# Chunk 0 of a two-layer feature-cross kernel: two unsplit halves of 512 columns with a program of its own, and twelve matmuls ahead of its first products

### What is the reference?

```python
# batch 1024, 32 fields, dim 64, float32
e = stack([tbl_f[ids[:, f]] for f in range(32)], axis=1)      # 1024 x 32 x 64
x0 = h = e
for i in (0, 1):                                              # W0: 128 x (32*32), W1: 128 x (64*32)
    z = einsum('bhd,bmd->bhmd', h, x0).reshape(batch, -1, dim)
    out = relu(einsum('bcd,oc->bod', z, W[i]) + b[i][None, :, None])
    if i == 0:
        h = out[:, :64, :]
        finals.append(out[:, 64:, :])
    else:
        finals.append(out)
z = sum(concatenate(finals, axis=1), axis=-1)                 # 1024 x 192
h = relu(concatenate([z, dense_ctx], axis=1) @ W_top1 + b_top1)
h = relu(h @ W_top2 + b_top2)
y = h @ W_top3
```

### What does the change do?

Chunk 0 gets code of its own. Its work is done in two halves of 512 columns, all of it in float32 without `high` and `low` parts, with weights that lie staged, and with six half-width slots in three of the four `whole` buffers. Its stores are waited for by halves; ScalarE's queue issues the loads of the second front pair, the sync queue the others. On VectorE and TensorE, 16 of its 20 half pairs come first, then layer 0 of chunk 1, the last four half pairs, and layer 0 of chunk 2; the loop then starts with layer 1 of chunk 1. TensorE does not wait for the low weights before chunk 0, and runs twelve float32 matmuls on loaded weights, into `acc1`, ahead of the first products. The table base moves to ScalarE's queue, and the load of the dense features behind the loop. Counts of the semaphores are shifted to match (left out below).

```diff
-EARLY = 2
+HALVES0 = 2
+HALF = COLS // HALVES0
+FIRST = [(h, ("l0", j)) for h in range(HALVES0) for j in range(2)]
+FIRST += [(h, u) for us in (L1[:4], L1[4:]) for h in range(HALVES0) for u in us]
+FIRST_SLOTS = 6
+WARM = 12
...
-        order = [(0, u) for u in L0]
-        for k in range(CHUNKS):
-            order += [(k, u) for u in L1[:EARLY]]
-            order += [(1, u) for u in L0] if k == 0 else []
-            order += [(k, u) for u in L1[EARLY:]]
+        order = [(1, u) for u in L0] + [(2, u) for u in L0]
+        for k in range(1, CHUNKS):
+            order += [(k, u) for u in L1]
...
+        def first(h, unit):
+            return FIRST.index((h, unit)) + 1
+
+        def half(h):
+            return slice(h * HALF, (h + 1) * HALF)
+
+        def first_slot(h, unit):
+            n = (first(h, unit) - 1) % FIRST_SLOTS
+            return whole[n // HALVES0][:, :, half(n % HALVES0)]
+
+        def first_weights(unit, e):
+            if unit[0] == "l0":
+                return w0_stage[:, unit[1] * PAIR + e, :]
+            if (unit, e) in WHOLE:
+                return w1_sb[:, WHOLE.index((unit, e)), :]
+            return w1_stage[:, CUT.index((unit, e)), :]
...
+        def twice(c):
+            return x_dram[bass.ds(number(c), 1), :, :, :].rearrange("a r f n -> (a r f) n")
+
+        def first_shifts(g, lo, hi, h):
+            src = twice((0, 0))[GROUPS * lo + g + 1:GROUPS * lo + g + 1 + FIELDS, half(h)]
+            return bass.AP(src.tensor, src.offset, [[COLS, FIELDS], [GROUPS * COLS, hi - lo], [1, HALF]])
...
-            low_part((0, 0), ("l0", 1))
+            rows((1, 1))
+            low_part((0, 1), ("l0", 1))
+            gather((1, 1))
+            pool.wait_ge(dve_low_made, count(dve_lows, (1, 0), ("l0", 0)))
+            low_part((1, 0), ("l0", 1))
...
             store((0, 0))
-            wait_stored((0, 0))
-            load_x4((0, 0))
-            load_front((0, 0), 0)
-            load_front((0, 0), 1)
+            for h in range(HALVES0):
+                sp.wait_ge(first_stored[h], 16 * GROUPS // HALVES0)
+                for g in range(GROUPS):
+                    rows = slice(g * FIELDS, (g + 1) * FIELDS)
+                    sp.dma_start(x4[rows, half(h)], twice((0, 0))[0:FIELDS, half(h)]).then_inc(first_x4_in[h], 16)
+                for g in range(GROUPS):
+                    rows = slice(g * FIELDS, (g + 1) * FIELDS)
+                    sp.dma_start(front[0][rows, 0:PAIR, half(h)], first_shifts(g, 0, PAIR, h))\
+                        .then_inc(first_front0_in[h], 16)
             store((0, 1))
-            load_back((0, 0))
+            for h in range(HALVES0):
+                for g in range(GROUPS):
+                    rows = slice(g * FIELDS, (g + 1) * FIELDS)
+                    sp.dma_start(back[rows, :, half(h)], first_shifts(g, FRONT, SHIFTS, h))\
+                        .then_inc(first_back_in[h], 16)
             wait_stored((0, 1))
-            sp.wait_ge(unit_made, count(pairs, (0, 0), ("l0", 1)))
-            sp.wait_ge(squares_made, 1)
+            sp.wait_ge(first_made, first(1, ("l0", 1)))
+            sp.wait_ge(first_squares_made, HALVES0)
             load_x4((0, 1))
             load_front((0, 1), 0)
             load_front((0, 1), 1)
             store((1, 0))
+            sp.wait_ge(first_made, first(1, ("a", 1)))
+            sp.wait_ge(unit_made, count(pairs, (0, 1), ("l0", 1)))
+            sp.wait_ge(squares_made, 1)
+            wait_stored((1, 0))
+            load_x4((1, 0))
+            load_front((1, 0), 0)
+            load_front((1, 0), 1)
+            sp.wait_ge(first_made, len(FIRST))
+            load_back((0, 1))
+            store((1, 1))
...
+            sp.dma_start(feats0[FEATS0:FEATS0 + DENSE, :], dense).then_inc(top_w_in, 16)
...
+            def first_product(h, unit):
+                kind, j = unit
+                n = first(h, unit)
+                if unit == ("l0", 0):
+                    dve.wait_ge(first_x4_in[h], 16 * GROUPS)
+                    dve.wait_ge(first_front0_in[h], 16 * GROUPS)
+                if unit == ("l0", 1):
+                    dve.wait_ge(first_front1_in[h], 16 * GROUPS)
+                if unit == ("b", 0):
+                    dve.wait_ge(first_h_b_ready, h + 1)
+                if unit == ("a", 0):
+                    dve.wait_ge(first_h_a_ready, h + 1)
+                if unit == ("b", 2):
+                    dve.wait_ge(first_back_in[h], 16 * GROUPS)
+                if n > FIRST_SLOTS:
+                    dve.wait_ge(first_used, n - FIRST_SLOTS)
+                x = x4 if kind == "l0" else h_a if kind == "a" else h_b
+                a = x[:, half(h)].rearrange("p (a n) -> p a n", a=1).to_broadcast([128, PAIR, HALF])
+                if j * PAIR < FRONT:
+                    b = front[0][:, j * PAIR:(j + 1) * PAIR, half(h)]
+                else:
+                    b = back[:, j * PAIR - FRONT:(j + 1) * PAIR - FRONT, half(h)]
+                dve.tensor_tensor(first_slot(h, unit), a, b, ALU.mult).then_inc(first_made, 1)
...
-            product((0, 0), ("l0", 0))
-            product((0, 0), ("l0", 1))
-            low_squares((0, 0))
-            low_part((0, 0), ("l0", 0))
+            for h, unit in FIRST[:-4]:
+                first_product(h, unit)
+            product((0, 1), ("l0", 0))
+            product((0, 1), ("l0", 1))
+            low_squares((0, 1))
+            low_part((0, 1), ("l0", 0))
+            for h, unit in FIRST[-4:]:
+                first_product(h, unit)
+            product((1, 0), ("l0", 0))
+            product((1, 0), ("l0", 1))
+            low_squares((1, 0))
+            low_part((1, 0), ("l0", 0))
 
             def step(c):
                 product(c, ("b", 0))
                 product(c, ("a", 0))
-                if is_zero(c):
-                    product((0, 1), ("l0", 0))
-                    product((0, 1), ("l0", 1))
-                    low_squares((0, 1))
-                    low_part((0, 1), ("l0", 0))
...
-            pe.wait_ge(w_low_ready, 1 + len(SPLIT))
+            pe.wait_ge(w0_ready, 3)
+
+            def first_use(h, unit):
+                kind, j = unit
+                acc = acc0 if kind == "l0" else acc1
+                start, stop = unit in (L0[0], L1[0]), unit in (L0[-1], L1[-1])
+                x = first_slot(h, unit)
+                pe.wait_ge(first_made, first(h, unit))
+                for e in range(PAIR):
+                    last = pe.matmul(acc[:, half(h)], first_weights(unit, e), x[:, e, :],
+                                     start=start and e == 0, stop=stop and e == PAIR - 1)
+                last.then_inc(first_used, 1)
+
+            def first_squares(h):
+                pe.wait_ge(first_squares_made, h + 1)
+                pe.matmul(acc0[:, half(h)], w0_sq_sb[:, :], squares[:, half(h)], start=False, stop=False)
...
+                pe.wait_ge(acc0_free, number(c))
...
-            layer0((0, 0))
+            for _ in range(WARM):
+                pe.matmul(acc1[:, 0:BANK], w1_sb[:, 0, :], w1_sb[:, 0:BANK // OUTS, :], start=True, stop=True)
+            for h in range(HALVES0):
+                first_use(h, ("l0", 0))
+                first_squares(h)
+                first_use(h, ("l0", 1))
+            for h, unit in FIRST[2 * HALVES0:-4]:
+                first_use(h, unit)
+            pe.wait_ge(w_low_ready, 1 + len(SPLIT))
+            layer0((0, 1))
+            for h, unit in FIRST[-4:]:
+                first_use(h, unit)
+            layer0((1, 0))
 
             def step(c):
-                layer1(c, L1[:EARLY])
-                if is_zero(c):
-                    layer0((0, 1))
-                layer1(c, L1[EARLY:])
+                layer1(c)
...
+            act.dma_start(base_sb[:, :], table_base).then_inc(ids_in, 16)
...
-            square((0, 0))
-            high_part((0, 0), ("l0", 0))
-            high_part((0, 0), ("l0", 1))
-            spread_b((0, 0))
-            spread_a((0, 0))
+            for h in range(HALVES0):
+                act.wait_ge(first_stored[h], 16 * GROUPS // HALVES0)
+                for g in range(GROUPS):
+                    rows = slice(g * FIELDS, (g + 1) * FIELDS)
+                    act.dma_start(front[0][rows, PAIR:FRONT, half(h)], first_shifts(g, PAIR, FRONT, h))\
+                        .then_inc(first_front1_in[h], 16)
+            for h in range(HALVES0):
+                act.wait_ge(first_x4_in[h], 16 * GROUPS)
+                act.activation(squares[:, half(h)], x4[0:FIELDS, half(h)], ACT.Square).then_inc(first_squares_made, 1)
+            for h in range(HALVES0):
+                act.wait_ge(first_used, first(h, ("l0", 1)))
+                for g in range(GROUPS):
+                    lo = HID + (g + 1) % 2 * FIELDS
+                    last = act.activation(h_b[g * FIELDS:(g + 1) * FIELDS, half(h)], acc0[lo:lo + FIELDS, half(h)],
+                                          ACT.Relu, bias=b0_sb[lo:lo + FIELDS, 0:1])
```

(157 more changed lines are left out.)

1 line of the change is left out of this document (removed).

### What does the profiler show before the change?

How to read it: one execution, slowest core, us unless ns; L and a number is a source line. 1 busy time by engine, 2 the same in 40 slices (tenths; PEclk the granted TensorE clock), 3 DMA queues, 4 the chain that set the end, 5 groups by cost and what they waited for, 6 DMA issues and landing times.

```text
span 2048.7 us, 28415 instructions
## 1 busy us (share of the span) xinstructions
PE 1993.8 (97%) x6984; PEld 1313.5 (64%) x6984; DVE 1960.1 (96%) x971; ACT 1714.4 (84%) x3096; POOL 1697.5 (83%) x836
## 2 busy tenths in 40 slices
PE   2899999999999999999999999999999999999999
PEld 1566666666666666666666666666666666666664
DVE  2999999999999999999999999999999999999991
ACT  3788888888888888888888898898898888888872
POOL 3789889889889889889889889889888888888850
PEclk9899999999999999999999999999999999999999
DMA  8687787787777777777778778778778778778740
GB/s 189 139 170 160 168 173 165 165 168 167 168 165 171 167 163 173 168 161 172 167 160 178 167 156 180 167 157 178 166 159 178 162 164 176 160 168 175 162 95 0
DMA packets 120866, 330.19 MB, mean 161 GB/s; under 512 B 25617, under 2 KB 42161, under 8 KB 120850
## 3 DMA queue, kind: packets, MB, share of 16 engines
q1 hardware_dynamic: 111746, 320.01, 72.6%
q0 software_dynamic: 8192, 8.40, 2.1%
q10 hardware_dynamic: 912, 1.59, 0.3%
HBM read 313.12 MB, written 16.78 MB: 161 GB/s over the span
## 4 chain that ended last, share of the span: by engine, by line
PE 94%; DVE 2%; ACT 2%; DMA 1%; issue 1%; SPq 0%; POOL 0%; ACTq 0%; DVEq 0%; POOLq 0%
PE acc L498 92%; DVE cut L420 1%; DVE whole L420 1%; DVE low L428 1%; PE h_a L565 1%; PE acc L565 1%; PE h_b L565 1%; DMA front<-x_twice 0%; ACT acc L616 0%; ACT high L584 0%; ACT h_b L599 0%; DMA base_sb<-in_table_base 0%; ACT h_a L607 0%; POOL gath L262 0%; SPq L324 0%
## 5 line engine op out<-in xcount | busy, mean ns | idle before, releaser
L274 POOL TENSOR_TENSOR low<-cut,high 128x1024 fp32r<-128x1024 f32 x512 | 1217.9, 2410 | 229.0 <-DVE low L428 102.0
L584 ACT ACTIVATE high<-cut 128x2048 fp32r<-128x2048 f32 x384 | 736.7, 1919 | 160.6 <-DVE cut L420 148.2
L498 PE MATMUL acc<-whole,w_sb 128*128 128x512 f32 x1792 | 810.8, 592 | 0.0
L498 PE MATMUL acc<-high,w_high 128*128 128x512 f32 x1536 | 563.6, 448 | 47.9 <-ACT high L584 44.6
L498 PEld LDWEIGHTS acc<-whole,w_sb 128*128 128x128 f32 x1792 | 339.0, 189 | 327.3 <-issue 307.2
L262 POOL DMA_INDIRECT gath<-in_tables,rows_sb x256 | 472.4, 1845 | 69.9 <-issue 64.4
L498 PE MATMUL acc<-high,w_low 128*128 128x512 f32 x1536 | 477.5, 392 | 0.0
L498 PEld LDWEIGHTS acc<-high,w_high 128*128 128x128 f32 x1536 | 285.8, 189 | 209.0 <-issue 147.6
L498 PE MATMUL acc<-low,w_high 128*128 128x512 f32 x1536 | 413.1, 391 | 4.7 <-DVE low L428 2.6
L420 DVE TENSOR_TENSOR cut<-x,front 128x2048 f32<-128x2048 f32 x128 | 324.1, 2532 | 17.0 <-DMA front<-x_twice 17.0
L498 PEld LDWEIGHTS acc<-low,w_high 128*128 128x128 f32 x1536 | 289.1, 188 | 67.5 <-DVE low L428 3.3
(11 more groups left out here) (46 smaller groups left out, 1082.2 us busy)
## 6 DMA issues: line engine op xcount, KB each, us to landing
front<-x_twice SPq DMA_DIRECT2D x512, 256.0 KB, 5.9
back<-x_twice SPq DMA_DIRECT2D x256, 512.0 KB, 8.5
x<-x_twice SPq DMA_DIRECT2D x256, 128.0 KB, 2.6
x_twice<-gath SPq DMA_DIRECT2D x256, 64.0 KB, 1.6
gath<-in_tables,rows_sb POOLq DMA_INDIRECT x256, 6.9
whole<-in_w_cut ACTq DMA_DIRECT2D x1, 576.0 KB, 6.4
front<-in_wt SPq DMA_DIRECT2D x1, 512.0 KB, 11.3
w_sb<-in_w_whole ACTq DMA_DIRECT2D x1, 448.0 KB, 7.0
```

The lines of the kernel that those rows point to most:

```text
L274: op = pool.tensor_tensor(l[:, e, :], made(c, unit)[:, e, :], h[:, e, :].bitcast(f32), ALU.subtract)
L498: last = pe.matmul(acc[:, cols], w, x[:, cols], start=start, stop=stop)
L584: act.activation(h[:, 0:n, :], made(c, unit)[:, 0:n, :], ACT.Copy).then_inc(high_made, 1)
```

### How fast was the old version?

| | before |
|---|---|
| median of 3 runs | 2050.18 us |
| the profiled execution's own time, and its span | 2050.51 us, 2048.7 us |
| TensorE matmul busy | 1993.8 us, 97% |
| VectorE busy | 1960.1 us, 96% |
| ScalarE busy, GpSimd busy | 1714.4 us (84%), 1697.5 us (83%) |
| share of TensorE in the chain that ended last | 94% |
| mean granted TensorE clock | 0.996 of full speed |

### What did the forecast say?

The prediction took VectorE and TensorE as both full from about 95 us on, so only entry into that state counts. TensorE's layer 0 of chunk 2 comes 17 us earlier: 2050.2 less 17 gives 2033 us, range 2025 to 2042.

### What happened to the run time?

New time over old: 0.9933, so faster.

The kernel takes 2036.09 us after the change (2034.08 to 2040.38, 4 runs) against 2050.68 us before, run beside it: a ratio of 0.9933, 95% interval 0.9915 to 0.9951. The medians differ by 14.6 us; the gain is under 1%, but its interval lies clear of 1.

A forecast was written before the change was run, and what follows sets the result against it.

The forecast's parts named there:

- Only the entry into the loop counts: Loop from about 95 us on: it stays as it is, so only the moment of reaching its full state counts.
- Which engine's entry counts: Entry into the loop: TensorE's layer 0 of chunk 2 at about 78 us, where it began at 94.82, 17 us earlier.
- the last term of my sum: TensorE from near 70 us: waits until about 78 us for chunk 1's sums, as ScalarE first waits for chunk 2's rows.
- VectorE's own entry: VectorE's first layer-1 pair of chunk 1: comes at about 73 us instead of 92.70.
- What removes the waits: Start-up: halves start products some 2 us earlier, spread and layer 1 overlap, no ScalarE copy stands between product and matmul.
- Unsplit products: Chunk 0 on TensorE: ten pairs of float32 matmuls take 35 us where a chunk costs 30.4.
- The strongest way to the other side: Chunk 1 and 2 loads arrive some 20 us later, TensorE restarts at half clock: about 2056 us; chance of slower 0.03.

### Why the prediction came out right

The forecast was 2033 us, within 2025 to 2042; the kernel takes 2036.09 us. The main cause of the gain is that VectorE, which paces the loop, enters it 16.3 us earlier: its first layer-1 product of chunk 2 comes at 106.75 us instead of 123.07. Working chunk 0 in halves is what this needs: with chunk 0's own program at full width the kernel took 2048.92 us against 2050.33 before, no difference (ratio 0.9994, 0.9984 to 1.0004). Halves without the rest of the change were not run, so what they are worth alone is not shown.

- **Only the entry into the loop counts.** Right. In eight profiled executions the end lay 1925.45 to 1926.21 us behind VectorE's first layer-1 product of chunk 2, wherever that product lay.
- **Which engine's entry counts.** This step of the forecast was wrong, though it gave nearly the right sum, which is luck: the two engines' gains happen to lie close together. I took 17 us from TensorE, which begins layer 0 of chunk 2 at 78.93 us (forecast 78) instead of 94.82, 15.9 us earlier. But TensorE's layer 1 of chunk 1 then starts only 13.9 us earlier (87.06 against 100.91), and the span is still 16.5 us shorter. VectorE sets it: with 9.1 us of VectorE work put ahead of the loop, TensorE's layer 0 of chunk 2 began within 0.4 us of where it had been, and the kernel still took 2044.53 us, 8.4 us more. TensorE's wait of 8.55 us for ScalarE's sums, the last term of my sum, was not what the end hung on. I had read both engines as full at 30.4 us a chunk from a row of VectorE; TensorE by itself takes 30.30 us and VectorE about 30.55 in the steady loop, so that TensorE, whose matmul on the squares of chunk 2 came 9.36 us after VectorE's first layer-1 product of chunk 1, makes up for it over the next chunks until the two are 6.0 us apart. I also had ScalarE wait there for the rows of chunk 2; its wait of 5.52 us ahead of their squares ended with TensorE's matmul on the squares of chunk 1.
- **VectorE's own entry.** I had it at 73 us and it came at 74.49, instead of 92.70: 18.2 us. Of these 1.9 us are given back within the next chunk, whose layer-1 product comes 32.3 us later and not 30.37, mostly because one product took 4.53 us.
- **What removes the waits.** I named earlier products, overlap, and the copies of ScalarE that fall away, and gave only the earlier first product a number, 2 us. Against the kernel before it was 2.4 us (24.61 for 27.05), but that is the small part of what the halves do. At full width the wait of VectorE for layer 0 was 13.57 us (before the change 11.2, with halves 4.20), and VectorE's first layer-1 product of chunk 2 came at 121.29 us. Halves in the computation alone, with loads of full width, brought it to 115.19 us and the kernel to 2042.42 us; loads by halves brought it to 106.75 us. Part of this last step is TensorE's clock, whose granted share was 0.50 from 28 to 40 us with whole loads and 1.00 from 28.8 us on with loads by halves.
- **Unsplit products.** I counted only their price on TensorE, 35 against 30.4 us, and not that they free VectorE, which is busy 39.03 us in the stage instead of 49.84. The freed work is worth less than it looks: 6.9 us of VectorE work put back into chunk 0 moved that product of chunk 2 by 4.3 us (1.2 us of it a first product that came later in that run) and the kernel to 2040.01 us, since 3.0 us fell into the wait for layer 0, which shrank from 4.20 to 1.22 us.
- **The twelve matmuls and the table base.** My sum had no term for either. Without the matmuls VectorE's product of chunk 2 came 2.6 us later in the trace; with the base back on the sync queue 2.4 us later. The times (2035.93 and 2037.12 us) can't tell either from the changed kernel's 2036.09, so neither is shown to shorten the kernel.
- **The strongest way to the other side**, late loads and a restart at half clock, half happened: the rows of chunk 2 came 2.37 and 2.55 us late, and after its 8.55 us of idle time TensorE's first records of chunk 2 ran at half clock (granted 0.50 over 78.9 to 83 us). Neither took 20 us.

What stays open: how much of the 14.5 us between full width and halves, and of the 8.4 us in it between whole and halved loads, is the clock; and why the four timed runs spread over 6 us, so that the medians differ by 14.6 us where the profiled spans differ by 16.5. The profiled execution was the fastest of these four, so differences of 2 to 3 us between single traces are within what one kernel does by itself.

### What carries over to other kernels?

When two engines are both full in a loop, find the one whose start the end follows (compare one instruction of it across runs with the end, and the time that each engine by itself takes for a round) before pricing a change of the start-up; the chain of waits can name the other, as here, where it gave TensorE 98%. In a serial start-up, cutting the first piece so that loads, products and spreads of its parts overlap can be worth more than taking work away: work taken from an engine that then waits buys nothing. A price in an engine's busy time counts only from the moment at which that engine stops waiting.

### What did the runs show of the hardware?

A VectorE product with both inputs in SBUF was held while GpSimd ran its subtractions. In the changed kernel GpSimd and VectorE stood like this (timelines of the two engines):

```profile
86.11 9.47 POOL L317 TENSOR_TENSOR low<-cut,high 128x1024 fp32r<-128x1024 f32 x4 [0.37 <-ACT high L692]
```

```profile
91.00 2.29 DVE L479 TENSOR_TENSOR whole<-h_a,back 128x2048 f32<-128x2048 f32 x1
...
93.19 4.53 DVE L479 TENSOR_TENSOR cut<-x,front 128x2048 f32<-128x2048 f32 x1
```

GpSimd ends at 95.58 us and the product 2.14 us later, at 97.72; the product of `h_a` (PSUM) and `back` just before took 2.29 us beside the same GpSimd work. With VectorE delayed by 9.1 us, GpSimd's last subtraction ended at 102.84 us and the same product (102.45 us, 2.53 us long) ended 2.14 us after that. The Trainium skill, "SBUF — State Buffer", section "SBUF: two separate sides", says that the pair of SBUF ports that VectorE and GpSimd share is an exclusive lock: a VectorE operation with two SBUF inputs and a GpSimd operation that reads SBUF can't hold it together, and the one that starts second waits. The rows agree.

TensorE's granted clock fell in the 5.07 us of idle time between the twelve matmuls and the first products: their first four records took 3.40 us, where eight took 3.70 us from 30.27 us on. The windows view of the two stretches (the last three figures are clock, DMA share, GB/s):

```profile
25.37:28.78 3.41, 2.89 (x4) 1.18 (x4) 1.99 (x3) 0.63 (x1) 0.00 (x0) 0.50 1.09 290
...
30.27:33.97 3.70, 3.70 (x10) 1.50 (x9) 0.48 (x1) 1.65 (x3) 0.00 (x0) 1.00 1.08 221
```

The Trainium skill, "TensorE: Matmul & The Clock Gate", section "What's actually happening", has the clock at 1.2 GHz when idle and 2.4 GHz when busy; the granted 0.50 and 1.00 in these rows agree.
